# Decoder of two layers on one core: block-quantised feed forward and latent attention as one stage

## The edit

One function takes the place of two. It runs over steps c from -4 to 15: step c holds the attention of item c, the front of the attention of item c+1, the down product of item c+2, the gate and up products of item c+3 and the quantisation of the input of item c+4 together with the inner values of item c+3, as one tile 1280 wide. The normalised output of the feed forward stays in one of three SBUF tiles (XM), from which the attention takes its input and its residual. The feed forward has two PSUM banks: the up products follow the gate products in the same banks once ScalarE has read these, and the turned values and the down product use parts of them. The turned exponentials have one PSUM bank where they had two. The steps are written out, where the attention was a hardware loop over pairs of items. In the diff the functions that compute the same as before are left out.

```diff
-        mx_feed_forward(nc, sh, sh.x_state[1], sh.x_state[2], (d["gate_t"], d["up_t"], d["down_t"]))
-        latent_attention(nc, sh, sh.x_state[2], sh.x_state[3], sh.q_stack[1], d["q_a"], d["kv_a_latent"],
-                         d["kv_a_rope"])
+        mx_latent_attention(nc, sh, sh.x_state[1], sh.x_state[3], sh.q_stack[1], (d["gate_t"], d["up_t"], d["down_t"]),
+                            d["q_a"], d["kv_a_latent"], d["kv_a_rope"])
...
+        XI = [sb(f"mx_xi{k}", [S, D + INNER], F32) for k in range(2)]
+        XM = [sb(f"mx_xn{n}", [S, D], F32) for n in range(3)]
...
-        p_t = [pb(f"p_t{n}", [128, 4, 128], F32) for n in range(2)]
+        p_t = pb("la_p_t", [128, 4, 128], F32)
+        p_m = [pb(f"mx_p_m{n}", [128, HALF], F32) for n in range(2)]
+        p_x = p_m[1][:, 0:128].bitcast(BF16).rearrange("p (c s) -> p c s", c=KC)
+        p_i = p_m[0][:, :].bitcast(BF16).rearrange("p (k s) -> p k s", k=8)
+        p_d = p_m[1][:, 0:D]
...
+            def turn_x(m):
+                pe.wait_ge(x_scaled, m + 1)
+                wait(pe, mx_ln_steps, 3 * (m - 2) + 1)
+                for c in range(KC):
+                    last = pe.transpose(p_x[:, c, :], QX[:, 128 * c:128 * c + 128], sh.identb[:, :])
+                last.then_inc(mx_turned, 1)
+            def gates(m):
+                pe.wait_ge(mx_copied, m + 1)
+                wait(pe, inner_copied, m - 1)
+                for f in range(2):
+                    for c in range(KC):
+                        last = pe.matmul(p_m[f][:, :], QXT[:, c, :], sh.w_gate[:, c, HALF * f:HALF * (f + 1)],
+                                         start=(c == 0), stop=(c == KC - 1))
+                    last.then_inc(gates_ready, 1)
+            def ups(m):
+                for f in range(2):
+                    pe.wait_ge(silu_done, 2 * m + f + 1)
+                    for c in range(KC):
+                        last = pe.matmul(p_m[f][:, :], QXT[:, c, :], sh.w_up[:, c, HALF * f:HALF * (f + 1)],
+                                         start=(c == 0), stop=(c == KC - 1))
+                    last.then_inc(ups_ready, 1)
+            def turn_inner(m):
+                pe.wait_ge(inner_scaled, m + 1)
+                if real(m + 1):
+                    pe.wait_ge(inner_done, 2 * (m + 1) + 1)
+                else:
+                    pe.wait_ge(inner_copied, m)
+                for k in range(8):
+                    last = pe.transpose(p_i[:, k, :], QI[:, 128 * k:128 * k + 128], sh.identb[:, :])
+                last.then_inc(inner_turned, 1)
+            def down(m):
+                pe.wait_ge(inner_copied, m + 1)
+                if real(m + 1):
+                    pe.wait_ge(inner_done, 2 * (m + 1) + 2)
+                else:
+                    pe.wait_ge(mx_ln_steps, 3 * (m - 1) + 1)
+                for k in range(8):
+                    last = pe.matmul(p_d, QIT[:, k, :], sh.w_down[:, k, :], start=(k == 0), stop=(k == 7))
+                last.then_inc(down_ready, 1)
...
+            def step(c):
+                now, later, inner, gate = real(c), real(c + 1), real(c + 2), real(c + 3)
+                if later:
+                    f0(c + 1)
+                if gate:
+                    turn_x(c + 3)
+                if now:
+                    scores(c, 2)
+                    turn_exps(c, 1)
+                    weigh(c, 0)
+                if gate:
+                    gates(c + 3)
+                if later:
+                    f1(c + 1)
+                if now:
+                    scores(c, 3)
+                    weigh(c, 1)
+                if later:
+                    rope(c + 1, 0)
+                if now:
+                    turn_exps(c, 2)
+                if gate:
+                    ups(c + 3)
+                if later:
+                    rope(c + 1, 1)
+                if now:
+                    weigh(c, 2)
+                    turn_exps(c, 3)
+                if later:
+                    f4(c + 1)
+                if inner:
+                    turn_inner(c + 2)
+                if later:
+                    queries(c + 1, 0)
+                if now:
+                    weigh(c, 3)
+                if later:
+                    queries(c + 1, 1)
+                if inner:
+                    down(c + 2)
+                if later:
+                    queries(c + 1, 2)
+                    queries(c + 1, 3)
+                    scores(c + 1, 0)
+                if now:
+                    turn_heads(c, 0)
+                    turn_heads(c, 1)
+                if later:
+                    scores(c + 1, 1)
+                    turn_exps(c + 1, 0)
+                if now:
+                    project(c)
+            for c in range(-AHEAD, B):
...
+            def inner(m):
+                for f in range(2):
+                    dve.wait_ge(ups_ready, 2 * m + f + 1)
+                    wait(dve, grid_steps, MX_STEPS * (m - 1) + PRODUCT_STEP + 1)
+                    at = slice(D + HALF * f, D + HALF * (f + 1))
+                    dve.tensor_tensor(XI[(m + 1) % 2][:, at], p_m[f][:, :], SG[f][:, :], ALU.mult).then_inc(inner_done, 1)
+            def quantize(k, steps):
+                part = grid_part(k)
+                blocks = slice(part.start // MX, part.stop // MX)
+                w = {what: tile[:, blocks if what in ("top", "inverse", "half") else part] for what, tile in grid.items()}
+                for s in steps:
+                    wait(dve, grid_steps, MX_STEPS * k + s)
+                    if s == 0 and k < B:
+                        dve.wait_ge(xi_loaded[k % 2], 16 * (k // 2 + 1))
+                    if s == 0 and k:
+                        dve.wait_ge(inner_done, 2 * k)
+                    if s == HALF_STEP:
+                        wait(dve, x_scaled, min(k, B))
+                        wait(dve, inner_scaled, k - 1)
+                    mx_step(dve, s, XI[k % 2][:, part], w).then_inc(grid_steps, 1)
...
+            def step(c):
+                now, later, down, gate = real(c), real(c + 1), real(c + 2), real(c + 3)
+                k = c + 4
+                grid_now = 0 <= k <= B
+                if now:
+                    maxima(c, 2)
+                    copy_exps(c, 1)
+                    if c:
+                        normalise(c - 1)
+                    divide(c, 0)
+                    maxima(c, 3)
+                if later:
+                    norm_qa(c + 1)
+                if now:
+                    divide(c, 1)
+                    copy_exps(c, 2)
+                if gate:
+                    inner(c + 3)
+                if later:
+                    rope1(c + 1)
+                if now:
+                    divide(c, 2)
+                if grid_now:
+                    quantize(k, (0,))
+                if now:
+                    copy_exps(c, 3)
+                if grid_now:
+                    quantize(k, (1, 2, 3))
+                if now:
+                    divide(c, 3)
+                if grid_now:
+                    quantize(k, (4,))
+                if later:
+                    queries(c + 1, 1)
+                if grid_now:
+                    quantize(k, (5, 6))
+                if down:
+                    mx_residual(c + 2)
+                if later:
+                    queries(c + 1, 3)
+                    maxima(c + 1, 0)
+                if down:
+                    mx_normalise(c + 2)
+                if now:
+                    f10(c)
+                if later:
+                    maxima(c + 1, 1)
+                    copy_exps(c + 1, 0)
+                if now:
+                    residual(c)
+            for c in range(-AHEAD, B):
```

More of the change, by code:

```diff
@@ L1782, in sb @@
         def sb(what, shape, dt):
-            return ctx.enter_context(nc.sbuf_tensor(f"la_{what}", shape, dt))
+            return ctx.enter_context(nc.sbuf_tensor(what, shape, dt))
         def pb(what, shape, dt):
-            return ctx.enter_context(nc.psum_tensor(f"la_{what}", shape, dt))
-        sem = stage_semaphores(nc, ctx, "la_")
-        WA = sb("wa", [128, KC, QKL], F32)
-        WR = sb("wr", [128, KC, L1_HEADS * ROPE], F32)
-        XF = [sb(f"xf{u}", [S, D], F32) for u in range(2)]
@@ L1815, in latent_attention @@
-        XN = [sb(f"xn{u}", [S, D], F32) for u in range(2)]
-        rest = sb("rest", [S, D], F32)
-        parts = [sb(f"parts{u}", [S, 3, D], BF16) for u in range(2)]
-        p_s = [pb(f"p_s{n}", [128, 4, 128], F32) for n in range(2)]
-        p_t = [pb(f"p_t{n}", [128, 4, 128], F32) for n in range(2)]
-        p_o = pb("p_o", [128, 4, 128], F32)
-        p_f = [pb(f"p_f{n}", [128, 512], F32) for n in range(2)]
+            return ctx.enter_context(nc.psum_tensor(what, shape, dt))
+        sem = stage_semaphores(nc, ctx, "ml_")
@@ new lines, in mx_latent_attention @@
+        XI = [sb(f"mx_xi{k}", [S, D + INNER], F32) for k in range(2)]
+        QX = sb("mx_qx", [S, D], BF16)
+        QXT = sb("mx_qxt", [128, KC, S], BF16)
```

(225 more changed lines are left out.)

620 lines of the change are left out of this document (145 added, 475 removed).

## The program it belongs to

```python
# feed forward of layer 0; both operands of each product are quantised in blocks of 32
def _mx_linear(x, w):
    return jnp.einsum('bsh,oh->bso', _q_act(x), _q_w(w))
gate = _mx_linear(x, w_gate)            # 256 -> 1024
up = _mx_linear(x, w_up)
inter = jax.nn.silu(gate) * up
return _mx_linear(inter, w_down)        # 1024 -> 256
...
# latent attention of layer 1; 16 heads, latent of 64, in float32
q = rmsnorm(hidden_states @ q_a_w, q_a_ln_w) @ q_b_w
kv_raw = hidden_states @ kv_a_w
kv_latent = rmsnorm(kv_raw[..., :KV_LORA], kv_a_ln_w)
k_rope = kv_raw[..., KV_LORA:].reshape(B, T, NUM_KV_HEADS, QK_ROPE)
...
scores = jnp.einsum('bqhd,bkhd->bhqk', q, k) * scale
probs = jax.nn.softmax(jnp.where(causal, scores, min), axis=-1)
attn = jnp.einsum('bhqk,bkhd->bqhd', probs, v)
return attn.reshape(B, T, NUM_HEADS * V_HEAD) @ o_w
```

## Where the time went without the edit

| | us |
|---|---|
| time, median of 3 runs | 1354.85 |
| lowest, highest | 1354.7, 1355.33 |
| profiled execution | 1354.72 |
| its span | 1352.9 |
| TensorE busy | 1080.3 |
| VectorE busy | 852.3 |
| ScalarE busy | 594.7 |
| GpSimd busy | 506.5 |

### One profiled run, no edit

How to read it: one execution, slowest core, us unless ns; L and a number is a source line. 1 busy time by engine, 2 the same in 40 slices (tenths; PEclk the granted TensorE clock), 3 DMA queues, 4 the chain that set the end, 5 groups by cost and what they waited for, 6 DMA issues and landing times. The chain is left out here.

```text
span 1352.9 us, 27646 instructions
## 1 busy us (share of the span) xinstructions
PE 1080.3 (80%) x9056; PEld 830.0 (61%) x9056; DVE 852.3 (63%) x2220; ACT 594.7 (44%) x1306; POOL 506.5 (37%) x975
## 2 busy tenths in 40 slices
PE   4778899568885566469999999999998588858997
PEld 3556676335552222269898998988987255535665
DVE  3468997368884999824444444444443488856886
ACT  2345555258884333223223332233321388854553
POOL 5256788623332344312322233222331333322232
PEclk8889999879997877879999999999998699989999
DMA  8799998255552411110100111001010555521111
GB/s 157 150 178 216 213 178 157 63 139 128 139 139 52 91 47 47 34 64 21 29 24 24 31 30 32 23 23 31 23 32 16 133 130 139 135 67 38 47 58 39
DMA packets 138274, 112.13 MB, mean 83 GB/s; under 512 B 16848, under 2 KB 130816, under 8 KB 138176
## 3 DMA queue, kind: packets, MB, share of 16 engines
q1 hardware_dynamic: 124864, 100.01, 31.4%
q10 hardware_dynamic: 11344, 8.72, 2.3%
q0 software_dynamic: 1968, 2.16, 1.0%
HBM read 68.91 MB, written 31.52 MB: 74 GB/s over the span
## 5 line engine op out<-in xcount | busy, mean ns | idle before, releaser
L389 DVE TENSOR_REDUCE ca_nm<-ca_p_s 128x2 f32<-128x512 f32 x256 | 168.3, 684 | 44.4 <-PE ca_p_s L298 42.3
L529 ACT ACTIVATE ca_pt<-ca_p_e 128x512 f32<-128x512 f32 x256 | 139.4, 595 | 10.2 <-PE ca_p_e L318 4.4
L318 PE MATMUL ca_p_e<-ca_qs,ca_ks 128*128 128x256 bf16 x512 | 100.1, 278 | 52.3 <-ACT ca_pt L529 50.4
L298 PE MATMUL ca_p_s<-ca_ks,ca_qs 96*128 96x256 bf16 x512 | 103.6, 287 | 30.9 <-DMA ca_ks<-k_stack 30.9
L2118 ACT ACTIVATE la_pq<-la_p_s,la_nm 128x128 f32<-128x128 f32 x256 | 72.9, 368 | 106.3 <-DVE la_nm L2158 106.3
L1951 PE MATMUL la_p_f<-la_qt,q_w 128*128 128x128 f32 x512 | 101.4, 280 | 12.5 <-ACT la_lt L2099 11.3
L1952 PE MATMUL la_p_f<-la_qt,q_w 128*128 128x128 f32 x512 | 99.0, 275 | 0.0
L521 ACT ACTIVATE ca_qs<-ca_p_m 32x1024 bf16<-32x1024 bf16 x64 | 65.0, 1016 | 74.2 <-PE ca_p_m L308 73.4
L1951 PEld LDWEIGHTS la_p_f<-la_qt,q_w 128*128 128x128 f32 x512 | 77.6, 192 | 16.3 <-ACT la_lt L2099 16.3
L318 PEld LDWEIGHTS ca_p_e<-ca_qs,ca_ks 128*128 128x128 bf16 x512 | 40.3, 98 | 76.3 <-ACT ca_qs L521 64.3
L61 POOL TENSOR_TENSOR la_kk<-la_lt,one 64x1024 f32<-64x1024 f32 x32 | 60.4, 1889 | 65.7 <-ACT la_lt L2099 64.4
(11 more groups left out here) (275 smaller groups left out, 2834.2 us busy)
## 6 DMA issues: line engine op xcount, KB each, us to landing
sa_qks<-sa_qkp SPq DMA_DIRECT2D x96, 128.0 KB, 5.2
ca_qs<-q_stack SPq DMA_DIRECT2D x32, 384.0 KB, 4.7
ca_ks<-k_stack SPq DMA_DIRECT2D x32, 384.0 KB, 5.6
ca_ct<-in_ctx_t SPq DMA_DIRECT2D x32, 128.0 KB, 5.4
ca_xr<-x_state SPq DMA_DIRECT2D x32, 128.0 KB, 2.1
x_state<-ca_xn SPq DMA_DIRECT2D x32, 128.0 KB, 2.0
k_stack<-sa_cxp SPq DMA_DIRECT2D x16, 192.0 KB, 3.1
q_stack<-sa_parts SPq DMA_DIRECT2D x16, 192.0 KB, 2.5
```

The costliest lines, as they stand in the source:

```text
L298: last = pe.matmul(p_s[n % 3][:, qc, :], QS[b % 3][0:STACK, h, 128 * qc:128 * qc + 128], KS[b % 3][0:STACK, h, :], start=True, stop=True)
L318: last = pe.matmul(p_e[h % 2][:, kc, :], KS[(2 * i + u) % 3][:, h, 128 * kc:128 * kc + 128], QS[(2 * i + u) % 3][:, h, :], start=True, sto ...
L389: dve.tensor_reduce(NM[u][:, h, :], p_s[(H * (2 * i + u) + h) % 3][:, :, :], AX.X, ALU.max, negate=True).then_inc(max_done, 1)
L529: act.activation(PT[h // 4][:, h % 4, :, :], p_e[h % 2][:, :, :], ACT.Exp, scale=SCALE).then_inc(exp_done, 1)
```

## On the chip

Faster: a run takes 7.5% less time than it did.

The changed kernel took 1252.51 us (median of 4 runs, 1251.56 to 1260.78) against 1355.09 us: the ratio is 0.9246 with a 95% interval of 0.9199 to 0.9294. The profiled execution has a span of 1250.8 us against 1352.9 and a mean granted TensorE clock of 0.948 against 0.923.

A forecast was written before the change was run, and what follows sets the result against it. TensorE in program order was taken to set attention items, VectorE nearly full in the feed forward. Fill 58 + 13 x 31.6 + 30 + 28 + 17 = 544 us against 615, 71 less; forecast 1282 us, range 1260 to 1312.

The forecast's parts named there:

- the direction: Whole kernel: forecast to become faster, chance 0.93, against 0.02 for within 0.2% and 0.05 for slower.
- The fill: From 425 us: quantisation, item 0's feed forward, second quantisation, normalisation and attention front, before overlapped items; about 58 us.
- The item: One overlapped step of attention plus feed forward: 28.2 us of old attention plus 3.4 net, 31.6 us, taken 13 times.
- the feed forward's TensorE part: Gate, up, down and transposes added to each attention item: about 5.7 us at clock 0.78, 4.5 at full clock.
- The transposes: Feed-forward transposes on TensorE, counted with gate, up and down products in the 5.7 us an item at clock 0.78.
- What the item gives back: Added TensorE work falling into existing gaps of each attention item, 0.8 us before the queries alone; 4.5 becomes 3.4 net.
- The prediction's own sum: Low stretch after cross attention to attention's end: 58 + 13 x 31.6 + 30 + 28 + 17 = 544 against 615 us, 71 less.
- The end of the old attention: In the kernel before, attention was taken to end about 1040 us, 615 us after the low stretch at about 425.
- VectorE fits, with perhaps a few waits: Overlapped item: VectorE gains about 8 us to reach 21 of 31.6; a little of each item may become waits.
- The strongest way to the slower side: Attention items: VectorE's inserted steps delay copies of exponentials and queries, items exceed 36.5 us, time 1360 us; slower chance 0.05.

## Afterwards

### Why the prediction was right on the side and wrong in its size

Shown to be the main cause: the feed forward no longer takes time of its own. Its VectorE, ScalarE and GpSimd work runs while TensorE works for the attention. With the same merged stage but the feed forward of all items ahead of the attention, the kernel took 1365.1 us against 1353.7 of the kernel before on that chip; with the overlap it took 1252.5. Per item, the old stage took 8.4 us and the overlapped one adds 3.15 us of TensorE work. That the direction was right, and for this reason, the runs bear out. Not all of the 102 us is the overlap's, though: with the feed forward ahead of the attention, the attention items still took 17.4 us less than before in all (398.3 against 415.7 us), with the loop written out (6 us by itself), the new order and a last item 5 us shorter. The loss of that kernel lies in its feed forward, 38.9 us longer than the old stage's. By an estimate from these numbers some 74 of the 102 us are the overlap's.

- **The fill, predicted at 58 us**, took 57.0: from the last normalisation of cross attention at 425.8 us to the first overlapped item at 482.8.
- **The item, predicted at 31.6 us**, took 30.12. This is the step that failed. The prediction put the feed forward's TensorE part at 4.5 us and gave back 1.1 for gaps, on an old item of 28.2 (28.35 measured). The part is 3.15 us, read from start to start in the new trace. The price was made by dividing the busy time of groups of matmuls by their number (0.39 us for 512 columns), and scaling by a mean clock of 0.78, which gives 0.30 us. In the dense stream the same matmul moves its successor by 0.215 us. The transposes went in at 0.9 us before scaling, without a row. The old feed forward's own timeline shows what was wrong:

```profile
490.73 0.59 PE L1595 MATMUL mx_p_up<-w_up,mx_qxt 128*128 128x512 bf16 x2
491.16 0.59 PE L1595 MATMUL mx_p_gate<-w_gate,mx_qxt 128*128 128x512 bf16 x2
...
507.05 1.03 PE L1595 MATMUL mx_p_gate<-w_gate,mx_qxt 128*128 128x512 bf16 x2 [0.48 <-ACT mx_qxt L1631]
507.88 1.06 PE L1595 MATMUL mx_p_up<-w_up,mx_qxt 128*128 128x512 bf16 x2
```

Two matmuls are recorded as 0.59 us, but the next pair starts 0.43 us after them: the recorded time of a group reaches past the start of the next, and the gate and the up row each count that piece. And the granted clock was 1.00 from 490 to 492 us and 0.50 from 507 to 510, where a pair takes 0.83 us: a matmul ran at the one or the other level, not at the mean. At clock 1.00 the start-to-start price is 0.215 us in the old stage too, so it could have been read there. The Trainium skill says in Perfetto Trace Analysis, Identifying the Most-Contended Engine, that matmul busy time does not tell how close a kernel is to the limit, because pipelined instructions look smaller in the trace. This trace agrees that it misleads, but here it misled the other way: 0.59 us recorded for a pair that costs 0.43.

- **What the item gives back, predicted as 1.1 us** (idle TensorE time of the old item that goes away), is 1.4. The old item of 28.35 us fell by 0.55 when the hardware loop alone was written out. Turning the next exponentials ahead of the output projection takes 0.44 more (27.80 to 27.36 us in the attention alone; these two kernels differ in more, but the wait of 0.47 us for the turned heads is gone in the second). Turning the inner values ahead of the first query group cuts a wait of 0.65 us to 0.20. Then 28.35 - 0.55 - 0.44 - 0.45 + 3.15 = 30.06 us, and 30.12 was measured. With these two placements put back the kernel took 1274.1 us and both waits returned. The loop's share had no term in the prediction.
- **Over 13 full items** the two errors are 13 x 1.48 = 19 us, the larger part of the 29.5 us between 1282 and 1252.5. With the item alone right, the forecast would have been 1263 us, inside its range of 1260 to 1312. The prediction's own sum, 71 us off 1355, makes 1284; the 1282 has no term for the other 2 us.
- **The end of the old attention, taken as 1040 us**, was 1049.4 by its last normalisation, so the stretch was 624 us and not 615. These 9 us are a misread mark: I took the stretch where TensorE's work thins out for the end. The old last item also was slow, 20.4 us from residual to residual against 15.4 after. Its trace shows the granted clock fall from 1.00 to 0.50, TensorE's 1.2 GHz level, at 1036 us, after it had been busy for 2.48 and 1.55 us of two stretches of 3 us; its last projection then took 6.30 us. In the changed kernel the clock stayed at 1.00 through the last item, with 2.11 and 2.11 us of such stretches, and the projection took 3.69. This is not the overlap's doing: with the overlap undone the last item took 15.4 us as well, at clock 1.00, while it took 17.8 with part of the matmuls left out and 19.2 with two placements in TensorE's order put back, both with the clock at 0.50 for a while. What decides it stays open.
- **"VectorE fits, with perhaps a few waits"** was right, with nothing to spare. With two more block maxima of 1.48 us each on VectorE in every item, each item grew by 1.39 us (1277.5 us in all): the one ahead of a copy of exponentials came out in full as a delay of TensorE, the other made no wait. The strongest way to the slower side, late copies, was a real mechanism; the order that was chosen stops just short of it, and the prediction had no number that showed so. That part was luck.
- **Matrix work sets the item**: with 1.51 us of matmuls left out, the item fell by 1.46.

### What to carry to other kernels

Where two neighbouring stages are bound by different engines, running one under the other can pay: the price of the light one is its share on the heavy one's bounding engine, here 3.15 us for 8.4. Price added matmuls by the distance between starts in a stretch of full clock, never by busy time over count. Place them where TensorE waits for a copy, and look at each copy's own slack in the program order, since a VectorE that was busy 13.6 to 16.0 of every 20 us hid both a place with room for at least 0.56 us and one with none.

### What the runs showed that I had not expected

Some of VectorE's tensor_scalar instructions wait for whole GpSimd instructions. In one item of the changed kernel (timeline, VectorE and GpSimd):

```profile
665.79 1.91 POOL L1442 TENSOR_TENSOR mx_qi<-mx_g_rounded,mx_g_half 128x1024 bf16<-128x1024 bf16 x1
...
666.37 1.47 DVE L2045 TENSOR_SCALAR la_xn<-la_y,la_mv,la_rstd 128x256 f32<-128x256 f32 x1
...
669.81 0.61 POOL L61 TENSOR_TENSOR la_parts<-la_xn,one 128x256 bf16<-128x256 f32 x1
669.88 0.41 DVE L1988 TENSOR_SCALAR la_qn<-la_p_f,la_rq 128x192 f32<-128x192 f32 x1
...
677.28 3.90 POOL L61 TENSOR_TENSOR la_kk<-la_lt,one 64x1024 f32<-64x1024 f32 x2 [4.67 <-ACT la_lt L1876]
...
679.47 1.76 DVE L1429 TENSOR_SCALAR mx_g_inverse<-mx_g_top 128x40 int32<-128x40 int32 x1
```

The normalisation took 1.47 us where it took 0.41 before, and ended within 0.15 us of GpSimd's scaling. A 40-element step (mx_g_inverse) took 1.76 us against 0.19 in the same way, behind GpSimd's copies of the latent. Where the added VectorE work moved it away from them, it took 0.18 us. Not every one waits: at 669.88 us a tensor_scalar that reads PSUM took its 0.41 us beside a GpSimd instruction. Together this is about 2.6 us an item of VectorE's busy time, (1.47 - 0.41) + (1.76 - 0.19). In the steady items TensorE did not wait for it. In the fill it did:

```profile
456.98 2.00 DVE L1974 TENSOR_SCALAR mx_xn<-mx_y,mx_mv,mx_rstd 128x256 f32<-128x256 f32 x1 [0.95 <-POOL mx_rstd L2127]
```

GpSimd's scaling began at 456.92 us, the normalisation at 456.98, and TensorE's first attention transpose could start only at 459.03: about 1.6 us of the 57 of the fill. By the Trainium skill's SBUF — State Buffer, Who interferes with whom, tensor_scalar can run in a mode that takes the port pair shared with GpSimd; whichever comes first holds the pair for its whole instruction, and the other blocks. The traces agree: in all three cases here GpSimd was first, and VectorE's instruction ended within 0.16 us of GpSimd's (at 667.84 and 667.70, 681.23 and 681.18, 458.98 and 458.82 us).
